# Block steps of a four-layer network: added squares and their chain one slot later, tanh of z in slots 3 and 5

## The chip, the cores and the metric

The kernel runs as one program on one core of a Trainium2 chip. The metric is the device time of the whole program in microseconds, as a median of several runs. The engines are TensorE (PE, matmuls, with weight loads as PEld), VectorE (DVE), ScalarE (ACT), GpSimd (POOL) and SyncE (SP, which here only issues DMAs).

## What is computed

The input x is (2, 64, 64, 64): two images of 64 by 64 tokens with 64 channels. Four stages each add to x what they compute from a group norm of x:

```python
x = x + _L0_conv_ref(_gn(x), 8, ...)     # pooled attention, then bilinear upsampling
x = x + _L1_conv_ref(_gn(x), ...)        # selective scan with 16 states
x = x + _L2_conv_ref(_gn(x), ...)        # two layers, each one block along rows, one along columns
x = x + _L3_conv_ref(_gn(x), ...)        # the same with other weights
```

Stages 2 and 3 are four blocks each, eight in all, and the change touches only these. One block is, for sequences of 64 tokens (xh has 8 heads of 16, Bm and Cm have 16 states, `_ssd` runs forwards and, on reversed sequences, backwards):

```python
def _ssd(xh, dt, A, Bm, Cm):
    cum = jnp.cumsum(dt * A, axis=1)
    decay = jnp.where(mask, jnp.exp(cum[:, :, None, :] - cum[:, None, :, :]), 0.0)
    scores = jnp.einsum('bln,bsn->bls', Cm, Bm)[..., None] * decay * dt[:, None, :, :]
    return jnp.einsum('blsh,bshp->blhp', scores, xh)

def _mamba2(x, Win, Wconv, bconv, dt_bias, A_log, D, gn_w, Wout):
    z, xh, Bm, Cm, dt = ...              # projections; xh, Bm, Cm through a causal conv and silu
    y = _ssd(xh, dt, A, Bm, Cm) + rev(_ssd(rev(xh), rev(dt), A, rev(Bm), rev(Cm)))
    y = y + D[None, None, :, None] * xh
    y = _rmsnorm(y.reshape(b, l, DIN) * jax.nn.silu(z), gn_w)
    return y @ Wout

xt = xt + _mamba2(_rmsnorm(xt, w), ...)
```

## The kernel before, in words

Everything stays in SBUF as 128 partitions (2 images x 64) by 4096 columns. Each engine has one instruction stream, written out by hand; the order of the text is the order on the engine, and semaphores (`sg(name)`, waited for with `wait_ge`) tie the streams together.

A block (`call`) begins with a part that norms, projects z and makes the decays, and then runs a loop over tau. A value of tau is called a slot here. The loop handles 64 products u of 128 x 512 (one for each pair of sequences), in a pipeline: in slot tau PE does the product of u = tau - 1 (`y`, L662), the second half of the decay exponent of u = tau + 2 (`decay_logs`) and the first half of that of u = tau + 3 (`distance`). These last two stand side by side and are the pair of L625 matmuls that every slot has. ACT takes, in slot tau, the exponential of u = tau + 2 (L925 or L929) and the absolute value of u = tau + 3 (L933). For u mod 8 of 2, 3 and 6 DVE does the latter instead, as a product with signs (L1473), and for u mod 8 of 0, 1 and 5 DVE multiplies the decays with the scores (L1453) and POOL only adds (L1022). For all others POOL multiplies (L1028). PE's product of u waits for POOL's `mixed`. Three PSUM banks rotate over u.

Between these steps stand the steps that come once for four or eight products. The function `every(tau, period, offset, count, moved)` says in which slot one is due: it gives i where tau = offset + period * i, and `moved` names slots for the last ones. By tau mod 8, in a group of eight products:

- PE: `project_x` in two halves (L588 and L593, slots 2 and 3, 6 and 7), `project_bc` (L606, slot 1), `scores` (L616, slot 5), `sum_squares` (L673, slot 6), `project_out` (L680, slot 0).
- ACT: tanh of x (L901, slots 0 and 4), tanh of B and C with their bias (L907 and L909, slot 3), tanh of z (L946, slots 2 and 4), the squares of the gated products (L956, slot 5), the load of the table with the logarithm (L960, slot 6), the logarithm and exponential that make the gate scale (L964 and L966, slot 7), and the load of the table with tanh (L935, slot 0).
- DVE: gating of x (L1395), of the products (`gate_y`, L1427), of z (`gate_z`, L1403, one slot behind the tanh of z: 3 and 5), of B and C (L1410, L1413, slot 4), scaling of the scores (L1420, slot 6), `scale_out` (L1435, slot 1), and in slots 7 and 0 of four groups the folding of the next block's weights (`fold_ahead`, all lines from L1083 to L1109).
- POOL: the addition of the two squares (`add_squares`, L1013), ahead of product u = 15, 23, ..., 63, and the growth of Y by the block's result (`grow`, L1009), ahead of u = 20, 28, ..., 60.

The chain of a group g is thus: squares on ACT, addition on POOL, sum over channels on PE (L673, into PSUM bank 7), logarithm and exponential on ACT, output projection on PE (L680), scaling on DVE, growth on POOL. Groups 6 and 7 have theirs behind the loop's last products, in the tail of the block.

The output projection of groups 0 to 5 writes the same bank that the sum stands in, and so it waits for the logarithm, which reads the sum:

```python
def project_out(g):
    if out_bank(g) == sum_bank(g):
        pe.wait_ge(sg("gate_log"), c * 8 + g + 1)
    pe.wait_ge(sg("gated"), c * 16 + 2 * g + 2)
```

The tanh of z also goes through bank 7, so `z_due` and the waits on `z_ready` and `scaled` keep the two uses apart. The names of the trace: `bank` is a PSUM bank, SQ, O, Z, SS, XP, `work` and `extra` are SBUF tiles, whose parts carry many things.

## Time and profile before

| | |
|---|---|
| time, median of 3 runs | 2497.51 us (2496.28 to 2503.52) |
| profiled execution, its own time | 2499.49 us |
| span of the profiled execution | 2497.6 us |
| PE busy | 1937.6 us, 78% |
| DVE busy | 1716.5 us, 69% |
| ACT busy | 1666.2 us, 67% |
| POOL busy | 1168.8 us, 47% |
| ends of the first and the last block (L1477) | 1064.7 and 2474.2 us |

The span is what the trace covers, from the first instruction to the last. The eight blocks follow one another at some 201 us each ((2474.2 - 1064.7) / 7). No engine is busy all the time; the shares are averages over stages that differ. How long something takes at one place of a block is read from the timeline, where each line has a start and a duration in us and, in brackets, how long its engine stood idle ahead of it and for whom. Durations of back-to-back instructions overlap a little, so that a step is better measured from start to start. The same slots recur eight times, and the stretches shown are of one block, that from about 1265 to 1465 us.

### The profile page before, as it was taken

The numbers are of one execution on the slowest core, as the hardware profiler recorded it, in microseconds if no ns is written. First come the engines' busy times: TensorE is split into PE (matmuls) and PEld (weight loads), VectorE is DVE, ScalarE is ACT, GpSimd is POOL, SyncE is SP. The second block draws the span as 40 slices with busy tenths as digits, with TensorE's granted clock in tenths as the row PEclk, the third lists the DMA queues.
The fourth block names the chain that finished last, engine by engine and source line by source line (L and its number), as shares of the span: only waits on it lengthen the run. The fifth ranks groups of instructions, "written<-read, shape, count | busy, mean of one in ns | idle before, by whom it ended". The sixth has DMA issues, their size and how long they took to land.

```text
span 2497.6 us, 58371 instructions
## 1 busy us (share of the span) xinstructions
PE 1937.6 (78%) x24134; PEld 979.7 (39%) x24134; DVE 1716.5 (69%) x2423; ACT 1666.2 (67%) x2731; POOL 1168.8 (47%) x922
## 2 busy tenths in 40 slices
PE   4367677676777679879869969967987996996995
PEld 3122222222222235435525535534543552553553
DVE  3488888888888767567657756756756765775663
ACT  1277667676676658757857857866775785785774
POOL 0044444444444526626616625633661661662563
PEclk7578898888988889889989979978988998997997
DMA  4000000000000021022012111102102201211111
GB/s 159 0 0 1 1 0 0 1 1 0 1 1 0 0 65 42 14 68 48 18 56 47 30 56 39 38 13 65 42 14 67 49 18 56 47 30 43 39 39 35
DMA packets 95513, 77.45 MB, mean 31 GB/s; under 512 B 65936, under 2 KB 74128, under 8 KB 94736
## 3 DMA queue, kind: packets, MB, share of 16 engines
q1 hardware_dynamic: 91984, 73.32, 11.7%
q8 instruction: 191, 3.13, 0.5%
q10 hardware_dynamic: 3264, 0.39, 0.1%
q14 instruction: 74, 0.61, 0.1%
HBM read 27.02 MB, written 11.53 MB: 15 GB/s over the span
## 4 chain that ended last, share of the span: by engine, by line
PE 47%; DVE 22%; ACT 12%; POOL 9%; issue 8%; DMA 1%; POOLq 0%; ACTq 0%; DVEq 0%; SPq 0%
PE bank L593 7%; PE bank L662 6%; PE bank L606 5%; PE bank L680 5%; PE bank L625 5%; DVE Z L1276 4%; PE bank L673 3%; PE bank L521 3%; POOL SQ L1028 3%; POOL O L1013 2%; PE bank L577 2%; ACT Z L825 2%; POOL SQ L1022 2%; ACT SS L830 2%; DVE XP L1342 2%
## 5 line engine op out<-in xcount | busy, mean ns | idle before, releaser
L984 POOL TENSOR_TENSOR Y<-Z 128x512 f32<-128x512 f32 x256 | 330.8, 1292 | 495.7 <-DVE Z L1276 327.0
L1022 POOL TENSOR_TENSOR SQ<-SQ,folded_weights 128x512 f32<-128x512 f32 x192 | 244.0, 1273 | 550.2 <-DVE SQ L1453 550.1
L1276 DVE TENSOR_TENSOR_SCAN Z<-SS,bank 128x512 f32<-128x512 f32 x256 | 309.7, 1210 | 0.5
L521 PE MATMUL bank<-Y,constants 128*128 128x512 f32 x512 | 297.6, 667 | 7.7 <-DVE bank L1284 7.6
L593 PE MATMUL bank<-folded_weights,work 128*64 128x128 f32 x4096 | 289.1, 286 | 0.0
L1028 POOL TENSOR_TENSOR SQ<-O,SQ 128x512 f32<-128x512 f32 x208 | 264.6, 1274 | 35.8 <-ACT O L929 30.1
L662 PE MATMUL bank<-SQ,work 128*32 128x64 f32 x8192 | 261.2, 228 | 0.6
L593 PEld LDWEIGHTS bank<-folded_weights,work 128*64 128x64 f32 x4096 | 227.0, 140 | 78.7 <-issue 78.7
L625 PE MATMUL bank<-SS,work 32*128 32x512 bf16 x1024 | 210.7, 391 | 60.4 <-ACT bank L933 45.0
L509 PE MATMUL bank<-work,Z 96*128 96x512 bf16 x256 | 113.6, 444 | 176.5 <-DVE Z L1276 176.5
L1395 DVE SCALAR_TENSOR_TENSOR work<-SQ,bank 64x512 f32<-64x512 f32 x256 | 175.4, 685 | 99.1 <-ACT SQ L901 97.0
L662 PEld LDWEIGHTS bank<-SQ,work 128*32 128x32 f32 x8192 | 186.6, 115 | 83.3 <-issue 76.0
L606 PE MATMUL bank<-work,folded_weights 128*32 128x512 f32 x1024 | 138.0, 658 | 91.2 <-DVE XP L1342 91.2
L662 PE MATMUL bank<-folded_weights,work 128*32 128x64 f32 x5120 | 184.3, 234 | 20.9 <-POOL SQ L1028 20.9
L1268 DVE TENSOR_TENSOR bank<-SS,bank 128x512 f32<-128x512 f32 x256 | 172.8, 681 | 32.2 <-PE bank L509 30.3
L925 ACT ACTIVATE bank<-bank 128x512 f32<-128x512 f32 x192 | 112.7, 587 | 122.7 <-PE bank L625 122.3
L933 ACT ACTIVATE bank<-bank 128x512 f32<-128x512 f32 x320 | 189.0, 591 | 0.0
L929 ACT ACTIVATE O<-bank 128x512 f32<-128x512 f32 x208 | 124.3, 598 | 90.2 <-PE bank L625 81.5
L1473 DVE TENSOR_TENSOR bank<-bank,constants 128x512 f32<-128x512 f32 x192 | 133.2, 694 | 71.1 <-PE bank L625 70.3
L1403 DVE SCALAR_TENSOR_TENSOR Z<-bank,Z 128x512 f32<-128x512 f32 x128 | 88.6, 692 | 114.7 <-ACT bank L946 112.9
L662 PEld LDWEIGHTS bank<-folded_weights,work 128*32 128x32 f32 x5120 | 115.4, 114 | 120.6 <-issue 77.9
L825 ACT ACTIVATE Z<-bank 128x512 f32<-128x512 f32 x256 | 151.0, 590 | 6.9 <-PE bank L513 5.8
(265 smaller groups left out, 3840.5 us busy)
## 6 DMA issues: line engine op xcount, KB each, us to landing
work<-XP SPq DMA_DIRECT2D x256, 134.0 KB, 2.4
decays_kept<-extra SPq DMA_DIRECT2D x24, 384.0 KB, 2.3
SS<-decays_kept SPq DMA_DIRECT2D x256, 24.0 KB
block_weights<-callw SPq DMA_DIRECT2D x8, 735.0 KB, 4.8
work<-decays_kept SPq DMA_DIRECT2D x240, 24.0 KB
Z<-state_sel SPq DMA_DIRECT2D x1, 2048.0 KB, 13.1
out<-O SPq DMA_DIRECT2D x2, 1024.0 KB, 8.5
constants<-consts SPq DMA_DIRECT2D x1, 1451.5 KB, 6.1
```

Of the source, the lines that this page charges most:

```text
L521: mm(bank[7], ident, hc[ta % 4], start=(ta % S1 == 0), stop=(ta % S1 == S1 - 1), skip_group_check=True).then_inc(sg("s1_acc"), 1)
L593: last = mm(bank[3][64 * b:64 * b + 64, 128 * j:128 * j + 128], XS[(k // 2) % 2][b][:, PADL * q + at:PADL * q + at + L], w, start=False, s ...
L606: last = mm(bank[6][32 * j:32 * j + 32, :], wbc[t][:, 32 * j:32 * j + 32], src, start=(t == 0), stop=(t == 1), tile_position=(0, 32 * j), ...
L625: return mm(bank[u % 3], LHS[r][h, 2 * a:2 * a + 128], cols[h, :, :], start=(k == 0), stop=(k == 1), tile_position=(32 * k, 0), skip_group ...
L662: last = mm(bank[4 + k % 2][32 * h4:32 * h4 + 32, a:a + 64], xs[:, 32 * h:32 * h + 32], by[:, 64 * h:64 * h + 64], start=first_ or multipl ...
L825: A(c_copy[te % 4], bank[C_BANKS[te % 2]], ACT.Copy).then_inc(sg("s1_c_copied"), 1)
L933: A(bank[u % 3], bank[u % 3], ACT.Abs).then_inc(sg("abs_by_act"), 1)
L984: g.tensor_tensor(hc[t_ % 4], hs[t_ % 4], c_copy[t_ % 4], ALU.mult).then_inc(sg("s1_hc"), 1)
L1022: g.tensor_tensor(MM[u % 3], MM[u % 3], Dhalf, ALU.add).then_inc(sg("mixed"), 1)
L1028: g.tensor_tensor(MM[u % 3].rearrange("p (h l) -> p h l", l=L), DK[u % 3].rearrange("p (h l) -> p h l", l=L), GM[(u // 8) % 2][:, 64 * (u ...
L1276: v.tensor_tensor_scan(hs[t_ % 4], decay1[t_ % 2], bank[B_BANKS[t_ % 3]], 0.0, ALU.mult, ALU.add).then_inc(sg("s1_h"), 1)
L1395: last = v.scalar_tensor_tensor(X2[k % 2].rearrange("p (n b e) -> p n b e", b=2, e=HP)[h, :, b, :], TX[h, :].rearrange("p (n e) -> p n e", ...
```

## The change

The slots by tau mod 8 of the steps above, before and now:

- PE: `sum_squares` from slot 6 to slot 7 (offset 14 to 15), `project_out` from slot 0 to slot 1 (16 to 17). In slot 1 it stands right ahead of `project_bc`.
- ACT: tanh of z from slots 2 and 4 to slots 3 and 5. The logarithm and exponential from slot 7 to slot 0, and the load of their table from slot 6 to slot 0, right ahead of the logarithm. The load of the tanh table from slot 0 to slot 1. The squares stay in slot 5.
- DVE: `gate_z` from slots 3 and 5 to slots 4 and 6, and ahead of `gate_x` and `gate_y`, `scale_out` from slot 1 to slot 2.
- POOL: the addition ahead of u = 16, 24, ..., 56 and, for groups 6 and 7, behind the last product. The growth ahead of u = 21, 29, ..., 61.

No instruction is added or taken away on any engine.

```diff
         def z_due(tau):
             m, r = divmod(tau, 8)
-            return 2 * m + (r == 4) if r in (2, 4) and 0 <= m < 8 else None
+            return 2 * m + (r == 5) if r in (3, 5) and 0 <= m < 8 else None
...
-                    for offset, work_, moved in ((16, project_out, ()), (-7, project_bc, ())):
+                    for offset, work_, moved in ((17, project_out, ()), (-7, project_bc, ())):
...
-                    for offset, work_, moved in ((-3, scores, ()), (14, sum_squares, ((6, L), (7, L + 1)))):
+                    for offset, work_, moved in ((-3, scores, ()), (15, sum_squares, ((6, L), (7, L + 1)))):
...
-                    if tau % 8 == 0 and 16 <= tau < L:
+                    if tau % 8 == 1 and 16 <= tau < L:
                         nc.scalar.preload_act_table_set(TANH_EXP)
...
-                    g = every(tau, 8, 14, NGROUP)
+                    g = every(tau, 8, 16, NGROUP, ((6, L + 2), (7, L + 3)))
                     if g is not None:
-                        nc.scalar.preload_act_table_set(LN_EXP)
-                    g = every(tau, 8, 15, NGROUP, ((6, L + 2), (7, L + 3)))
-                    if g is not None:
+                        if g < 7:
+                            nc.scalar.preload_act_table_set(LN_EXP)
                         act.wait_ge(sg("squares_psum"), c * 8 + g + 1)
...
                 for u in range(L):
-                    if u >= 15 and (u - 15) % 8 == 0:
-                        add_squares((u - 15) // 8)
-                    if u >= 20 and (u - 20) % 8 == 0:
-                        grow((u - 20) // 8)
+                    if u >= 16 and (u - 16) % 8 == 0:
+                        add_squares((u - 16) // 8)
+                    if u >= 21 and (u - 21) % 8 == 0:
+                        grow((u - 21) // 8)
...
+                add_squares(6)
                 add_squares(7)
...
                     i = z_due(tau - 1)
+                    if i is not None:
+                        gate_z(i)
                     for offset, work_, moved in ((-3, gate_x, ()), (6, gate_y, ((15, L + 1),))):
                         k = every(tau, 4, offset, 16, moved)
                         if k is not None and (k > 0 or offset != -3):
                             work_(k)
-                    if i is not None:
-                        gate_z(i)
                     ends = ((6, L + 2), (7, L + 3))
-                    for offset, work_, moved in ((17, scale_out, ends), (-4, gate_bc, ()),
+                    for offset, work_, moved in ((18, scale_out, ends), (-4, gate_bc, ()),
```

On PE, from the pair of slot 0 on, in the first group of a block that has a chain. L680 is the output projection, L662 the product, L606 the projection of B and C. Before:

```order
L625 MATMUL bank<-SS,work 128x512 [waits abs_by_dve]
L625 MATMUL bank<-SS,work 128x512 [waits multiplied]
L680 MATMUL bank<-Z,folded_weights 128x512 [waits gated,gate_log]
L680 MATMUL bank<-Z,folded_weights 128x512
L662 MATMUL bank<-SQ,work 32x64 [waits mixed,gated,x_ready]
L662 MATMUL bank<-SQ,work 32x64 x7
L625 MATMUL bank<-SS,work 128x512 [waits abs_by_dve]
L625 MATMUL bank<-SS,work 128x512 [waits multiplied]
L606 MATMUL bank<-work,folded_weights 32x512 [waits gm_ready,x_rows1]
```

Now:

```order
L625 MATMUL bank<-SS,work 128x512 [waits abs_by_dve]
L625 MATMUL bank<-SS,work 128x512 [waits multiplied]
L662 MATMUL bank<-SQ,work 32x64 [waits mixed,gated,x_ready]
L662 MATMUL bank<-SQ,work 32x64 x7
L625 MATMUL bank<-SS,work 128x512 [waits abs_by_dve]
L625 MATMUL bank<-SS,work 128x512 [waits multiplied]
L680 MATMUL bank<-Z,folded_weights 128x512 [waits gated,gate_log]
L680 MATMUL bank<-Z,folded_weights 128x512
L606 MATMUL bank<-work,folded_weights 32x512 [waits gm_ready,x_rows1]
```

The output projection moved from between two pairs to behind the second, and the two pairs have only the short product of slot 1 between them.

On ACT, from the end of slot 6 to slot 1 of the same group. L901 is the tanh of x, L956 to L966 are named above; in the changed text the logarithm is L963, its exponential L965 and its table load L961. Before:

```order
L933 ACTIVATE bank<-bank 128x512 [waits distances]
L960 ACT_TABLE_LOAD
L925 ACTIVATE bank<-bank 128x512 [waits decay_logs]
L964 ACTIVATE O<-bank,constants 128x512 [waits squares_psum]
L966 ACTIVATE O<-O 128x512 [waits gate_log]
L929 ACTIVATE SQ<-bank 128x512 [waits mixed,decay_logs]
L935 ACT_TABLE_LOAD
L901 ACTIVATE SQ<-bank 128x512 [waits x_ready,x_projected]
L929 ACTIVATE O<-bank 128x512 [waits mixed,decay_logs]
```

Now:

```order
L933 ACTIVATE bank<-bank 128x512 [waits distances]
L925 ACTIVATE bank<-bank 128x512 [waits decay_logs]
L929 ACTIVATE SQ<-bank 128x512 [waits mixed,decay_logs]
L901 ACTIVATE SQ<-bank 128x512 [waits x_ready,x_projected]
L961 ACT_TABLE_LOAD
L963 ACTIVATE O<-bank,constants 128x512 [waits squares_psum]
L965 ACTIVATE O<-O 128x512 [waits gate_log]
L929 ACTIVATE O<-bank 128x512 [waits mixed,decay_logs]
L933 ACTIVATE bank<-bank 128x512 [waits distances]
L935 ACT_TABLE_LOAD
```

The load stood ahead of slot 7's exponential; it now stands behind slot 0's exponential and tanh of x, with the logarithm right behind it.

On ACT, slots 3 to 5. Before:

```order
L946 ACTIVATE bank<-Z 128x512 [waits scaled,z_ready,z_copied]
L925 ACTIVATE bank<-bank 128x512 [waits decay_logs]
L907 ACTIVATE SQ<-bank,small 128x512 [waits bc_ready,bc_projected]
L909 ACTIVATE bank<-bank,block_weights 128x512 [waits bc_tanh]
L929 ACTIVATE O<-bank 128x512 [waits mixed,decay_logs]
L933 ACTIVATE bank<-bank 128x512 [waits distances]
L901 ACTIVATE SQ<-bank 128x512 [waits x_ready,x_projected]
L946 ACTIVATE bank<-Z 128x512 [waits scaled,z_ready,z_copied]
L929 ACTIVATE O<-bank 128x512 [waits mixed,decay_logs]
L933 ACTIVATE bank<-bank 128x512 [waits distances]
L956 ACTIVATE O<-Z 128x512 [waits squares_psum,gated]
```

Now:

```order
L925 ACTIVATE bank<-bank 128x512 [waits decay_logs]
L946 ACTIVATE bank<-Z 128x512 [waits scaled,z_ready,z_copied]
L907 ACTIVATE SQ<-bank,small 128x512 [waits bc_ready,bc_projected]
L909 ACTIVATE bank<-bank,block_weights 128x512 [waits bc_tanh]
L929 ACTIVATE O<-bank 128x512 [waits mixed,decay_logs]
L933 ACTIVATE bank<-bank 128x512 [waits distances]
L901 ACTIVATE SQ<-bank 128x512 [waits x_ready,x_projected]
L929 ACTIVATE O<-bank 128x512 [waits mixed,decay_logs]
L933 ACTIVATE bank<-bank 128x512 [waits distances]
L946 ACTIVATE bank<-Z 128x512 [waits scaled,z_ready,z_copied]
L956 ACTIVATE O<-Z 128x512 [waits squares_psum,gated]
```

Each tanh of z (L946) moved down, the first to behind slot 3's exponential, the second to behind slot 5's exponential and absolute value.

## Rows read from the trace of the kernel before

**Rows 1.** Waits over the whole span: engine and line, whom it waited for, us, times, longest.

```profile
PE bank L625 <- ACT bank L933: 45.0, 76, 0.8
PE bank L673 <- POOL O L1013: 27.7, 40, 0.8
```

**Rows 2.** Timeline of PE, one group of eight slots: start, us, engine, line, operation.

```profile
1372.88 0.47 PE L625 MATMUL bank<-SS,work 32*128 32x512 bf16 x2 [0.59 <-ACT bank L933]
...
1377.28 1.13 PE L673 MATMUL bank<-O,constants 128*128 128x512 f32 x2 [0.77 <-POOL O L1013]
...
1380.86 0.39 PE L625 MATMUL bank<-SS,work 32*128 32x512 bf16 x2
1381.17 1.98 PE L680 MATMUL bank<-Z,folded_weights 128*128 128x512 f32 x4
1383.09 0.43 PE L662 MATMUL bank<-SQ,work 128*32 128x64 f32 x16
...
1383.77 1.93 PE L606 MATMUL bank<-work,folded_weights 128*32 128x512 f32 x16
1385.52 0.41 PE L662 MATMUL bank<-SQ,work 128*32 128x64 f32 x16
...
1391.50 0.47 PE L625 MATMUL bank<-SS,work 32*128 32x512 bf16 x2 [0.59 <-ACT bank L933]
```

**Rows 3.** Timeline of ACT in slots 6 to 0 of the same group.

```profile
1376.87 1.28 ACT L960 ACT_TABLE_LOAD   x1
1379.35 0.58 ACT L925 ACTIVATE bank<-bank 128x512 f32<-128x512 f32 x1 [1.20 <-PE bank L625]
1379.84 0.68 ACT L964 ACTIVATE O<-bank,constants 128x512 f32<-128x512 f32 x1
...
1381.28 0.60 ACT L929 ACTIVATE O<-bank 128x512 f32<-128x512 f32 x1
1381.89 1.28 ACT L935 ACT_TABLE_LOAD   x1
1383.19 0.60 ACT L901 ACTIVATE SQ<-bank 128x512 f32<-128x512 f32 x1
```

**Rows 4.** Timeline of ACT in slots 2 to 4 of the same group.

```profile
1387.29 0.59 ACT L946 ACTIVATE bank<-Z 128x512 f32<-128x512 f32 x1
1388.42 0.58 ACT L925 ACTIVATE bank<-bank 128x512 f32<-128x512 f32 x1 [0.55 <-PE bank L625]
1388.92 0.68 ACT L907 ACTIVATE SQ<-bank,small 128x512 f32<-128x512 f32 x1
1389.63 0.66 ACT L909 ACTIVATE bank<-bank,block_weights 128x512 f32<-128x512 f32 x1
1390.35 0.60 ACT L929 ACTIVATE O<-bank 128x512 f32<-128x512 f32 x1
1390.85 0.59 ACT L933 ACTIVATE bank<-bank 128x512 f32<-128x512 f32 x1
```

**Rows 5.** Timeline of PE, slots 0 and 1 of the block's second group.

```profile
1325.43 0.39 PE L625 MATMUL bank<-SS,work 32*128 32x512 bf16 x2
...
1326.65 0.39 PE L625 MATMUL bank<-SS,work 32*128 32x512 bf16 x2 [0.47 <-DVE bank L1473]
```

**Rows 6.** Timeline of DVE, slot 7 of a group with weight folding.

```profile
1360.86 0.69 DVE L1473 TENSOR_TENSOR bank<-bank,constants 128x512 f32<-128x512 f32 x1
```

**Rows 7.** Timeline of ACT, POOL and PE at the block's last products.

```profile
1447.49 0.60 ACT L929 ACTIVATE SQ<-bank 128x512 f32<-128x512 f32 x1 [0.18 <-PE bank L625]
...
1449.20 1.26 POOL L1013 TENSOR_TENSOR O<-O 128x512 f32<-128x512 f32 x1 [1.02 <-ACT O L956]
...
1451.73 0.44 PE L662 MATMUL bank<-folded_weights,work 128*32 128x64 f32 x8 [2.42 <-POOL SQ L1028]
```

**Rows 8.** PE by stretches of 4 us: us, busy, granted clock, DMA share, GB/s.

```profile
1336.00:1340.00 4.00, 3.71 (x46) 0.70 0.19 41
...
1412.00:1416.00 4.00, 3.90 (x25) 0.59 0.20 43
```

## The prediction

> **What bounds the kernel now.** I read three views in this order: the total of waits, the timeline of one group of eight slots on TensorE (PE) and ScalarE (ACT), and the granted clock by stretches. A slot is one value of tau (64 and some per block, eight blocks), and slots are named below by tau mod 8. In the timeline a group of eight slots lasts from the pair of L625 matmuls in slot 5 to the next such pair, 1391.50 - 1372.88 = 18.62 us [rows 2]. PE issues almost without a break there; its only waits are 0.59 us in slot 5, for the absolute value that ACT takes (L933), and 0.77 us in slot 6, for the sum of squares on GpSimd (POOL) [rows 2]. Over the kernel these two are 45.0 and 27.7 us [rows 1]. So the group is bound by PE's order of issue plus these waits, and an engine that comes late at a PE wait lengthens it one for one. The change has to be read at PE's waits.
>
> I count from the pair in slot 5 (time 0 = 1372.88). Before, the group runs [rows 2]: sum of squares L673 at 4.40 after the wait of 0.77, pair of slot 0 at 7.98, projection L680 at 8.29, product L662 of slot 1 at 10.21, L606 at 10.89, product of slot 2 at 12.64, next pair of slot 5 at 18.62.
>
> **The sum of squares, one slot later on PE and POOL.** The addition on POOL is now behind the product of slot 7, and L673 behind slot 7's L593 instead of slot 6's. The addition's input does not come earlier, but PE reaches L673 later, so its wait of 0.77 goes; the group's other work up to slot 0 is the same, and the pair of slot 0 stands at 7.98 - 0.77 = 7.21. Such waits sum to 27.7 us in 40 times [rows 1], 3.5 us a block, of which 0.77 lies behind the last full group and is counted with the tail: **-2.7 us a block**. What is late next stands one slot on.
>
> **Slots 0 and 1 lose their cover.** L680 took 1.92 us between the pair of slot 0 and the product of slot 1. Without it, PE comes to the pair of slot 1 before VectorE has multiplied the distance that the pair of slot 0 made. The block's second group, before the projections begin, shows the bare place: 1325.43 to 1326.65 is 1.22 us from pair to pair, 0.47 of it waiting for DVE L1473 [rows 5]. The pair of slot 1 is thus at 8.43 and PE is ready for L680 at 8.43 + 0.32 = 8.75: **+0.47 us** a group.
>
> **The logarithm ahead of the projection.** L680 waits for gate_log, because the projection writes the bank that the logarithm (L964 before) reads. Before, ACT loaded the table in slot 6, where it then waited 1.20 us for PE anyway [rows 3], and L964 ended at 1380.52, 0.65 before L680. Now ACT's order in slot 0 is exponential, tanh of x, table load, logarithm. The exponential can't start ahead of the pair of slot 0: it follows it by 0.42 (1380.86 to 1381.28). From there by the rows' starts [rows 3]: 0.49 to the tanh, 0.61 to the load, 1.30 for the load (1381.89 to 1383.19), 0.68 for the logarithm. It ends at 7.21 + 0.42 + 0.49 + 0.61 + 1.30 + 0.68 = 10.71, and 0.06 later PE may start L680 (as abs, ending 1391.44, lets L625 start at 1391.50). PE was ready at 8.75: **+2.02 us** a group. Both L680 and L606 follow in one slot, 1.92 + 1.75, and the product of slot 2 stands at 14.44 instead of 12.64. Queued behind L680 are L606 and all of slot 2, so nothing on PE fills the hole. This wait exists in no row of before: its lower end is 0 (if ACT were ahead), its upper end the whole chain without overlap, 3.5 us; I take 2.02, since each link has its row.
>
> Five full groups of each block have both terms: 5 x (0.47 + 2.02) = **+12.5 us a block**. At the sixth the projection lands in the thin end of the block, counted below.
>
> **Tanh of z in slots 3 and 5.** Slot 4's exponential started at 1390.35, 0.06 after ACT's L909 ended at 1390.29 [rows 4]; PE released it at the same moment (its row names no wait). There is no slack. In slot 3 the tanh of z now stands ahead of the tanh of B and C (L907, L909), and adds an instruction whose start to start is 0.5 (L925 1388.42 to L907 1388.92). Slot 4's exponential and the absolute value behind it, on which PE waits 0.59 already, come later by 0.35 (if starts overlap as elsewhere) to 0.5: I take 0.40. It falls in all seven groups in which L907 is issued: **+2.8 us a block**. The other tanh goes from slot 4 to slot 5, ahead of the squares, where slot 5's exponential and absolute value move ahead of it: the squares end where they did (about 3.1), and the addition has a slot more. DVE's gating of z waits 0.2 longer; with it moves DVE's chain of slots 6 to 0. In four groups that chain carries weight folding: there L1473 ended at 1361.55, 7.29 after its group's start (1354.26, one period ahead of 1372.88) [rows 6]; 0.2 later that is 7.5, against PE's 7.21. My estimate for the four, from 0.05 to 0.45 each: **+0.8 us a block**.
>
> **The tail of the block.** POOL's addition for group 6 stood ahead of the last product and waited 1.02 for the squares; PE waited 2.42 for that product (1451.73) [rows 7]. It now stands behind it. The exponential was done at 1448.09, so POOL bounds next: the growth of group 5 moves from ahead of product 60 to ahead of product 61, and starts later because L680 does. Three products of about 1.25 behind it bring the last one about 1.1 earlier than before; the projections after it are bound by PE and take the same. I take **-0.9 us a block**, bounds 0 and -2.4. The table load that moves here into the tail stands before the logarithm of group 6, while PE is busy with its projections (L673 to L680): nothing.
>
> **The sum**: -2.7 + 12.5 + 2.8 + 0.8 - 0.9 = 12.5 us a block, eight blocks: +100 us. The profiled execution took 2499.5 (span 2497.6), 2 us over the median 2497.5; so 2599.5 in its frame, **2598 us** as a median.
>
> **Rivals.** *The clock falls more often.* The granted clock is 1.00 (2.4 GHz) in nearly all stretches of a block, and falls to 1.2 GHz about twice ahead of the tail: 0.70 and 0.59 over 4 us [rows 8]. That costs 0.3 x 4 = 1.2 to 0.41 x 4 = 1.6 us each. What PE did before the second was a wait of 0.59 and small matmuls; now there will be 1.0 us of wait in slot 5 and 2.5 in slots 0 and 1. Each further fall a block is +1.2 to 1.6, x 8 = 10 to 13 us. Against it: groups with both old waits ran at 1.00 mostly. With three more a block: 2635. The Trainium skill, "TensorE: Matmul & The Clock Gate", section "A second HAM failure mode: psum-queue depth-cycling", says that frequent short idles between groups of matmuls make the clock go to and fro; that speaks for this rival.
>
> *A load in a chain costs more than 1.30.* In rows 3 the next activation starts 1.30 after the load's start, but the load stood apart from any PE wait. If another 1.4 were needed before the logarithm, 5 x 1.4 x 8 = +56: 2654. The Trainium skill, "ScalarE: Activation LUTs", section "What ACT_TABLE_LOAD costs", states a drain of about 1380 ns on top of the load's 1283; the row shows the 1283 and no drain behind it, so by the row this is unlikely.
>
> *Faster.* The place is L680 in slot 1: if ACT's logarithm ended by 8.75 there, if DVE's L1473 were done too and the tanh of z found room in slot 3, only the removed waits would count: -2.7 - 0.9 = -3.6 us a block, 2469 us. It decides at 2.0 us of lead on ACT, which has none, since its slot 0 starts with an exponential that PE releases. *No effect* would need the load hidden (-1.3), as a load run ahead in ACT's idle time of slot 7, and the tanh free as well; what is left would be 5 x 1.2 - 3.6 + 0.8 = 3.2 us a block, still 2523, so real sameness needs more than that.
>
> **How the numbers follow.** Forecast mechanism with the clock about as before, 2575 to 2622: 0.58. More clock falls, 2622 to 2670: 0.22. Load dearer: 0.03. Smaller penalty (part of the wait covered), 2506 to 2575: 0.08. Faster by over 0.3%: 0.05; within 0.3%, about what a measurement of this kernel can tell from no change: 0.04. Slower by over 0.3%: 0.91. The range of 8 in 10 reaches from 2560 (the tanh free, -22, and the tail at its lower bound, -12) to 2655 (four to five more falls, or the dearer load).
>
> **What would show it.** In the changed profile: PE L680 waiting for ACT's logarithm 40 times or more with about 2.0 us; PE L673 with hardly any wait; PE L625 waiting for DVE L1473 about 0.5 in slot 1; the wait for L933 grown from 0.59 to about 1.0; groups of 20.7 to 21 us. If L680 shows no wait, the central term is wrong; if its wait is right and the time is beyond 2622, the clock's row tells why.

## The result and the profile after

| | before | after |
|---|---|---|
| time, median of 4 runs of each | 2497.17 us | 2709.86 us (2707.66 to 2712.89) |
| ratio, 95% interval | | 1.085 (1.082 to 1.087) |
| span of the profiled execution | 2497.6 us | 2705.9 us |
| mean granted clock of PE | 0.881 | 0.851 |
| PE busy | 1937.6 us | 2045.5 us |

The change makes the kernel 213 us slower. I forecast 100 us, and the time lies far above the range of 2560 to 2655.

The row of the engines in the profile after has busy time, share of the span and instructions. PE's instructions are no more than before, yet it was busy for 108 us longer:

```profile
PE 2045.5 (76%) x24134; PEld 1024.0 (38%) x24134; DVE 1690.5 (62%) x2423; ACT 1662.6 (61%) x2731; POOL 1174.4 (43%) x922
```

The waits of the changed kernel over its span (engine and line, whom it waited for, us, times, longest) that answer to [rows 1]:

```profile
PE bank L680 <- ACT O L963: 93.3, 48, 2.0
PE bank L625 <- ACT bank L933: 64.0, 72, 1.0
PE bank L625 <- DVE bank L1473: 30.7, 72, 0.7
```

The third wait was 9.6 us in 24 times before. The wait of L673 for POOL is nearly gone (27.7 to 3.4 us), the wait for the absolute value grew from 45.0 to 64.0, and the projection waits for the logarithm, 1.94 us each. That is the mechanism that I forecast.

The timeline of PE in the changed kernel, for one group, as [rows 2] of before:

```profile
1433.82 0.47 PE L625 MATMUL bank<-SS,work 32*128 32x512 bf16 x2 [0.97 <-ACT bank L933]
1434.24 1.15 PE L616 MATMUL bank<-extra,work 32*64 32x64 f32 x32
...
1436.21 1.70 PE L593 MATMUL bank<-folded_weights,work 128*64 128x128 f32 x16
...
1440.67 1.13 PE L673 MATMUL bank<-O,constants 128*128 128x512 f32 x2
...
1442.31 0.39 PE L625 MATMUL bank<-SS,work 32*128 32x512 bf16 x2
...
1443.53 0.39 PE L625 MATMUL bank<-SS,work 32*128 32x512 bf16 x2 [0.47 <-DVE bank L1473]
1445.87 2.92 PE L680 MATMUL bank<-Z,folded_weights 128*128 128x512 f32 x4 [1.96 <-ACT O L963]
1448.72 2.63 PE L606 MATMUL bank<-work,folded_weights 128*32 128x512 f32 x16
...
1453.97 1.09 PE L593 MATMUL bank<-folded_weights,work 128*64 128x128 f32 x16
...
1457.52 0.47 PE L625 MATMUL bank<-SS,work 32*128 32x512 bf16 x2 [0.97 <-ACT bank L933]
```

From pair to pair the group lasts 23.70 us, not 20.7 to 21. The three waits, 0.97, 0.47 and 1.96, are the forecast ones. What is new stands in the second column. The same matmuls of L593 take 1.70 in slot 6 and 1.09 two rows from the end; L680 takes 2.92 where it took 1.98, L606 2.63 where it took 1.93 [rows 2]. These are matmuls at the lower clock.

The chain on ACT in the same group, as [rows 3]:

```profile
1442.73 0.60 ACT L929 ACTIVATE O<-bank 128x512 f32<-128x512 f32 x1 [2.66 <-PE bank L625]
1443.23 0.59 ACT L901 ACTIVATE SQ<-bank 128x512 f32<-128x512 f32 x1
1443.84 1.28 ACT L961 ACT_TABLE_LOAD   x1
1445.13 0.69 ACT L963 ACTIVATE O<-bank,constants 128x512 f32<-128x512 f32 x1
```

PE's pair of slot 0 (1442.31) releases the exponential at 1442.73; tanh of x, load and logarithm follow without a break, the logarithm ends at 1445.82 and L680 starts at 1445.87. So every link of the chain is within 0.01 us of the forecast.

The same group by stretches of 1 us (columns as in [rows 8]) shows the clock:

```profile
1435.00:1436.00 1.00, 1.00 (x33) 1.00 0.18 37
1436.00:1437.00 1.00, 1.00 (x13) 0.77 0.21 29
...
1439.00:1440.00 1.00, 1.00 (x8) 0.52 0.30 50
1440.00:1441.00 1.00, 1.00 (x15) 1.00 0.02 3
...
1444.00:1445.00 1.00, 0.00 (x0) 1.00 0.58 129
1445.00:1446.00 1.00, 0.13 (x1) 1.00 0.04 11
1446.00:1447.00 1.00, 1.00 (x3) 0.89 0.00 0
1447.00:1448.00 1.00, 1.00 (x3) 0.50 0.00 0
...
1450.00:1451.00 1.00, 1.00 (x12) 0.90 0.00 0
```

The clock goes from 2.4 to 1.2 GHz twice in the group. The first low stretch, from 1436 to 1440 (0.50 or little over in between), follows the pair that had waited 0.97 us; the second begins within a microsecond of the projection's start behind its wait of 1.96, and has the rest of the projection and most of L606 in it.

**The account.** I measured each block in pieces, between the scores (L616) of its eight groups, as means in us. They are of eight blocks; those of the last column are of six, since the last block has no next one and the step from stage 2 to stage 3 (56.9 and 57.2 us) is left out:

| kernel | 1st to 2nd | 2nd to 3rd | five full groups | tail, to L1477 | L1477 to the next first L616 |
|---|---|---|---|---|---|
| before | 13.69 | 15.34 | 94.80 | 34.09 | 41.12 |
| after | 14.08 | 15.95 | 117.60 | 35.99 | 41.54 |
| difference | +0.39 | +0.61 | +22.80 | +1.90 | +0.42 |

The sum is 26.1 us a block, 209 for eight, and the spans differ by 208.3. The 40 full groups of the changed kernel last 23.5 to 23.8 us in 36 cases and 22.1 in four; those of before 18.6 in 26 cases and 19.4 to 20.9 in the others. How much of the 22.8 is wait and how much is clock can't be read from these two kernels alone. The experiments separate them.

### The profile page after: what moved, and what is told of

It is laid out like the page before. It is cut to its first block, busy times and chain, and to the rows that moved or that the text cites. A ratio compares the mean times of both kernels' runs of the same rounds, so it can differ in the third digit from the quotient of the medians.

```text
span 2705.9 us, 58371 instructions
## 1 busy us (share of the span) xinstructions
PE 2045.5 (76%) x24134; PEld 1024.0 (38%) x24134; DVE 1690.5 (62%) x2423; ACT 1662.6 (61%) x2731; POOL 1174.4 (43%) x922
## 4 chain that ended last, share of the span: by engine, by line
PE 51%; ACT 19%; DVE 19%; issue 7%; POOL 3%; DMA 1%; ACTq 0%; POOLq 0%; DVEq 0%; SPq 0%
PE bank L593 9%; PE bank L680 6%; PE bank L662 6%; PE bank L625 6%; PE bank L606 5%; DVE Z L1276 4%; PE bank L673 3%; PE bank L521 3%; ACT L961 3%; PE bank L616 2%; PE bank L577 2%; ACT SS L830 2%; ACT Z L825 2%; DVE XP L1342 2%; DVE bank L1268 2%
## 5 line engine op out<-in xcount | busy, mean ns | idle before, releaser
L1473 DVE TENSOR_TENSOR bank<-bank,constants 128x512 f32<-128x512 f32 x192 | 134.1, 699 | 332.5 <-PE bank L625 332.4
L593 PE MATMUL bank<-folded_weights,work 128*64 128x128 f32 x4096 | 323.2, 308 | 0.0
L593 PEld LDWEIGHTS bank<-folded_weights,work 128*64 128x64 f32 x4096 | 255.4, 154 | 88.7 <-issue 88.7
L625 PE MATMUL bank<-SS,work 32*128 32x512 bf16 x1024 | 216.5, 404 | 95.1 <-ACT bank L933 64.0
L662 PE MATMUL bank<-SQ,work 128*32 128x64 f32 x8192 | 266.8, 231 | 4.0 <-POOL SQ L1021 3.1
L680 PE MATMUL bank<-Z,folded_weights 128*128 128x512 f32 x256 | 184.6, 868 | 93.3 <-ACT O L963 93.3
L606 PE MATMUL bank<-work,folded_weights 128*32 128x512 f32 x1024 | 150.9, 712 | 91.2 <-DVE XP L1342 91.2
L662 PEld LDWEIGHTS bank<-SQ,work 128*32 128x32 f32 x8192 | 189.8, 117 | 69.8 <-issue 54.5
L662 PE MATMUL bank<-folded_weights,work 128*32 128x64 f32 x5120 | 189.9, 239 | 9.5 <-POOL SQ L1027 9.5
L1395 DVE SCALAR_TENSOR_TENSOR work<-SQ,bank 64x512 f32<-64x512 f32 x256 | 175.5, 685 | 33.0 <-ACT SQ L901 23.3
L1027 POOL TENSOR_TENSOR SQ<-SQ 128x512 f32<-128x512 f32 x112 | 142.3, 1271 | 114.7 <-ACT SQ L929 67.9
L1435 DVE TENSOR_TENSOR O<-bank,O 128x512 f32<-128x512 f32 x64 | 44.3, 692 | 211.6 <-PE bank L680 146.6
```

Of the source, the lines that this page charges most:

```text
L593: last = mm(bank[3][64 * b:64 * b + 64, 128 * j:128 * j + 128], XS[(k // 2) % 2][b][:, PADL * q + at:PADL * q + at + L], w, start=False, s ...
L606: last = mm(bank[6][32 * j:32 * j + 32, :], wbc[t][:, 32 * j:32 * j + 32], src, start=(t == 0), stop=(t == 1), tile_position=(0, 32 * j), ...
L625: return mm(bank[u % 3], LHS[r][h, 2 * a:2 * a + 128], cols[h, :, :], start=(k == 0), stop=(k == 1), tile_position=(32 * k, 0), skip_group ...
L662: last = mm(bank[4 + k % 2][32 * h4:32 * h4 + 32, a:a + 64], xs[:, 32 * h:32 * h + 32], by[:, 64 * h:64 * h + 64], start=first_ or multipl ...
L680: last = mm(bank[out_bank(g)], wog[hd], Z2[:, TOK * hd + BANK * g:TOK * hd + BANK * g + BANK], start=(hd == 0), stop=(hd == 1))
L1027: g.tensor_tensor(MM[u % 3].rearrange("p (h l) -> p h l", l=L), DK[u % 3].rearrange("p (h l) -> p h l", l=L), GM[(u // 8) % 2][:, 64 * (u ...
```

## The experiments

Two theories stood at the start. **Clock:** the waits are as forecast, 2.06 to 2.12 us a group, and the rest is half-speed stretches that the waits bring about. **Dearer chain:** the hole or the moved instructions cost more than their waits show. The clock theory can be tried without touching the waits' causes: let PE do something useless while it waits. If the time falls although PE has more to do, it was the clock.

### e3_filler: the change, with two more projections inside the hole

```diff
                 def project_out(g):
+                    if g < 6:
+                        pe.wait_ge(sg("gm_ready"), c * 8 + g + 2)
+                        for hd in range(2):
+                            mm(bank[6], wog[hd], Z2[:, TOK * hd + BANK * g:TOK * hd + BANK * g + BANK],
+                               start=(hd == 0), stop=(hd == 1))
```

The added matmuls write a bank that nobody reads before it is written anew.

> The changed kernel with added work: ahead of each L680 of groups 0 to 5, PE does the same two projections once more into PSUM bank 6, which is free there and is overwritten by L606 next; nobody reads them. They take 1.9 us at full clock and lie in the hole in which L680 waits 1.96 us for the logarithm. Theory (the hole itself makes the clock fall behind it): L680 and L606 run at full clock, a group is 1.5 us shorter although PE does more, 22.2 us, the time falls by 6 x 1.5 x 8 = 72 us to about 2638 us. Rival (the falls come at a rhythm of their own, or from elsewhere): the time stays at 2710 us or grows, since filler at half clock takes 3.8 us and pushes L680 back by 1.9 us.

Measured: 2603.41 us, ratio to before 1.041 (1.039 to 1.043), so 106 us less than the change, with more work on PE. Span and granted clock of its core:

```profile
core 0: 2600.3 us, clock 0.892
```

PE at the hole (L679 is the added projection, L685 the real one), and by 1 us:

```profile
1434.51 0.39 PE L625 MATMUL bank<-SS,work 32*128 32x512 bf16 x2 [0.70 <-DVE bank L1478]
1434.82 1.98 PE L679 MATMUL bank<-Z,folded_weights 128*128 128x512 f32 x4
1436.64 1.96 PE L685 MATMUL bank<-Z,folded_weights 128*128 128x512 f32 x4
```

```profile
1434.00:1435.00 1.00, 0.49 (x3) 1.00 0.94 214
1435.00:1436.00 1.00, 1.00 (x3) 1.00 0.76 178
1436.00:1437.00 1.00, 1.00 (x3) 1.00 0.00 0
```

The real projection starts as late as it would with the hole, and takes 1.96 instead of 2.92. 27 of the 40 groups last 20.7 us: the length of the changed group without a fall is thus **20.69**, 2.06 above before's 18.63. Four more, of 21.3 us, have no fall either; in them DVE also folds weights, and PE waits 1.44 us for DVE in slot 1. I had expected one fall to stay, the one in slot 6; in these 31 groups it went too, though its wait was not filled. So a fall does not depend on the wait ahead of it alone: filling the hole, which lies in the group before, took most of them away.

### e2_tanh_only: before, with the tanh of z in slots 3 and 5

```diff
-            return 2 * m + (r == 4) if r in (2, 4) and 0 <= m < 8 else None
+            return 2 * m + (r == 5) if r in (3, 5) and 0 <= m < 8 else None
...
                     i = z_due(tau - 1)
+                    if i is not None:
+                        gate_z(i)
...
-                    if i is not None:
-                        gate_z(i)
```

> The kernel before with one part of the change alone: tanh of z in slots 3 and 5, its gating on DVE in slots 4 and 6. Term of the prediction: the wait of L625 for ACT in slot 5 grows from 0.59 to about 1.0 in seven groups, 2.8 us a block, 2519 us, with the clock as before. Theory of the clock (the longer wait in slot 5, with the small matmuls about it, is enough to make it fall in slot 6 of each group): half speed in slot 6 costs 1.5 us, of which the wait of 0.77 for the addition takes up half, so a group is about 19.8 us and the time about 2540 us. Rival (the fall in slot 6 needs the later parts of the change): 2519 us and no more falls than before.

Measured: 2558.65 us, 1.024 (1.020 to 1.029), granted clock 0.860. One of the forecast's smaller terms, +2.8 us a block, costs 7.3 us a block when it stands alone. The waits of this kernel say that the wait is as forecast, 0.91 us on average in place of 0.59:

```profile
PE bank L625 <- ACT bank L933: 65.3, 72, 1.0
```

Its full groups last 19.1 us in 20 cases and 19.5 to 21.1 in the other 20. 19.09 - 18.63 = 0.46 is the price of the moved tanh in a group (0.40 forecast).

### e6_tanh_filled: e2 with one unread matmul in slot 5

```diff
+                    if tau % 8 == 5 and 0 < tau < L - 8:
+                        pe.wait_ge(sg("multiplied"), c * multiplied_until(L - 1) + multiplied_until(tau))
+                        for _ in range(1):
+                            mm(bank[(tau + 3) % 3], wog[0], xn_group(0), start=True, stop=True)
```

It stands ahead of the pair, where PE waits for the absolute value, and writes 512 columns into a bank that the pair then overwrites.

> The kernel with the tanh of z alone moved (2559 us, groups of 19.07 us without a fall and up to 21.1 with one), with added work: in slot 5 of seven groups PE multiplies one tile of 512 columns into the bank that the next distance overwrites, about 0.96 us, inside its wait of 0.97 for the absolute value; nobody reads it. Theory (the clock falls for want of PE's activity about that wait): the falls in the loop go, all groups are 19.1 us, and the time is that of the term without the clock, 8 x 7 x 0.45 = 25 us over the kernel before, less what before itself loses to falls: 2505 to 2520 us. Rival (the falls come at their own rhythm, whatever PE does there): as many falls as without the filler, 2559 us or above.

Measured: 2514.42 us, 1.0044 (1.0029 to 1.0059); all 40 groups last 19.1 us.

```profile
core 0: 2513.3 us, clock 0.893
```

One matmul that does nothing takes 44 us out of e2. By pieces of a block (as in the account, us):

| kernel | 1st to 2nd | 2nd to 3rd | five full groups | tail | head |
|---|---|---|---|---|---|
| before | 13.69 | 15.34 | 94.80 | 34.09 | 41.12 |
| e2_tanh_only | 14.07 | 17.08 | 98.45 | 35.14 | 42.16 |
| e6_tanh_filled | 14.08 | 15.57 | 95.49 | 33.78 | 42.08 |

Of e2's excess, the longer wait by itself is 0.38 + 0.23 + 5 x 0.46 = 2.9 us a block, 23 us. In the pieces up to the tail e2 has another 1.51 (17.08 - 15.57) and 3.00 (98.45 - 5 x 19.09) by the clock, where before has 94.80 - 5 x 18.63 = 1.65; that is 2.9 a block more, 23 us again, and e2's tail adds 1.05 a block, 8 us, which the filler also takes back. The head (from L1477 to the next first L616) is 1.0 longer in both kernels, so slot 5's falls are not its cause.

One thing more stands in the waits of e6: PE still waits 1.02 us for POOL ahead of L673 in slot 6 (49.0 us in 48 times), and no full group has a fall. A wait of this length does not bring one by itself.

### e5_chain_only: the change, with the tanh of z as before

```diff
-            return 2 * m + (r == 5) if r in (3, 5) and 0 <= m < 8 else None
+            return 2 * m + (r == 4) if r in (2, 4) and 0 <= m < 8 else None
...
                     i = z_due(tau - 1)
-                    if i is not None:
-                        gate_z(i)
...
+                    if i is not None:
+                        gate_z(i)
```

`gate_z` stands behind `gate_x` and `gate_y` again.

> The changed kernel with the tanh of z back in slots 2 and 4 and its gating in slots 3 and 5, so the chain's move alone. Theory: the hole ahead of L680 stays at about 2 us, the wait in slot 5 is 0.59 again. Without any fall of the clock a group is 20.2 us; the hole makes the clock fall, 1.5 us each. If one fall a group is left (the one behind the hole): 21.7 us a group, about 2620 us. If both stay (the hole alone makes both): 23.2 us, about 2685 us.

Measured: 2655.22 us, 1.061 (1.059 to 1.063), granted clock 0.863, between the two expectations. The projection waits 90.1 us in 48 times. The groups come in three lengths, and the starts of the scores show two of them, 1242.34 - 1218.87 = 23.47 with two falls and 1393.33 - 1372.98 = 20.35 with none:

```profile
1218.87 1.15 PE L616 MATMUL bank<-extra,work 32*64 32x64 f32 x32
1242.34 1.15 PE L616 MATMUL bank<-extra,work 32*64 32x64 f32 x32
...
1372.98 1.15 PE L616 MATMUL bank<-extra,work 32*64 32x64 f32 x32
1393.33 1.15 PE L616 MATMUL bank<-extra,work 32*64 32x64 f32 x32
```

24 groups are of the longest kind (23.3 to 23.6), 8 in the middle (21.7 to 22.0) and 8 of the shortest. The steps give 1.5 us a fall. The shortest is 20.33 - 18.63 = +1.70, by the forecast 0.47 + 2.02 - 0.77 = 1.72. So the chain alone, with the old wait of 0.59 in slot 5, already makes two falls in most groups.

### e4_sum_only: before, with addition and sum one slot later

```diff
-                    for offset, work_, moved in ((-3, scores, ()), (14, sum_squares, ((6, L), (7, L + 1)))):
+                    for offset, work_, moved in ((-3, scores, ()), (15, sum_squares, ((6, L), (7, L + 1)))):
...
-                    if u >= 15 and (u - 15) % 8 == 0:
-                        add_squares((u - 15) // 8)
+                    if u >= 16 and (u - 16) % 8 == 0:
+                        add_squares((u - 16) // 8)
...
+                add_squares(6)
                 add_squares(7)
```

The logarithm, its loads and the projection stay where they were before.

> The kernel before with two parts of the change alone: POOL's addition one product later and PE's sum L673 in slot 7 instead of 6. The loads, the logarithm in slot 7, the projection in slot 0, the growth and the tanh of z stay where they were. Theory (the wait of 0.77 at L673 is real and goes, the tail's last product comes earlier, and the projection still covers slot 0 to 1; the logarithm now waits for L673 and ends about when PE comes to L680, wait under 0.2): a group 17.9 us instead of 18.62, the block's tail 1 to 2 us shorter, together 4.5 to 5.5 us a block, about 2458 us. Rival (the logarithm comes late, as in the change, and PE waits at L680 instead of at L673): 2490 to 2500 us.

Measured: 2455.09 us, 0.981 (0.980 to 0.983), a gain of 1.9%. PE waits for the logarithm nowhere and for the addition hardly at all (0.6 us in all); a full group, from the pair of slot 5 to the next, 1186.52 - 1168.73 = 17.79:

```profile
1168.73 0.47 PE L625 MATMUL bank<-SS,work 32*128 32x512 bf16 x2 [0.59 <-ACT bank L933]
...
1174.22 1.12 PE L673 MATMUL bank<-O,constants 128*128 128x512 f32 x2
...
1175.86 0.39 PE L625 MATMUL bank<-SS,work 32*128 32x512 bf16 x2
1176.18 1.99 PE L680 MATMUL bank<-Z,folded_weights 128*128 128x512 f32 x4
...
1186.52 0.47 PE L625 MATMUL bank<-SS,work 32*128 32x512 bf16 x2 [0.59 <-ACT bank L933]
```

Here the whole gain of the change is had without its costs: L680 keeps slot 0, where it covers DVE's multiplication for slot 1, and ACT has the logarithm done in time, since it loaded the table in slot 6. The tail is 2.4 us shorter as well (31.65 for 34.09). 11 groups still have one fall, 19.29 - 17.78 = 1.5 us.

### e7_sum_filled: e4 with an unread matmul of 256 columns in slot 5

The filler is that of e6, half as wide, since this wait is 0.59 us:

```diff
+                    if tau % 8 == 5 and 0 < tau < L - 8:
+                        pe.wait_ge(sg("multiplied"), c * multiplied_until(L - 1) + multiplied_until(tau))
+                        for _ in range(1):
+                            mm(bank[(tau + 3) % 3][:, 0:256], wog[0], XP3[:, 0:4, 3:3 + L], start=True, stop=True)
```

> The kernel with the addition and the sum alone moved (2455 us, groups of 17.78 us without a fall, 19.29 with one), with the same kind of filler, 256 columns, about 0.48 us, inside the wait of 0.59 in slot 5. Theory: the remaining one or two falls a block in the loop go, 1.5 us each, groups all 17.8 us, 2430 to 2445 us. Rival: the filler does not fit or the falls are not tied to it: 2455 us or above.

Measured: 2433.57 us, 0.972 (0.970 to 0.974), all 40 groups at 17.8. This version beats both kernels, and the change by 276 us.

```profile
core 0: 2430.0 us, clock 0.892
```

### e1_load_apart: the load out of the chain

The change, but ACT loads the logarithm's table in slot 7, and takes logarithm and exponential of the gate in slot 0 ahead of the tanh's load and of tanh of x:

```diff
-                    if tau % 8 == 1 and 16 <= tau < L:
+                    if tau % 8 == 0 and 16 <= tau < L:
+                        make_gate(tau // 8 - 2)
                         nc.scalar.preload_act_table_set(TANH_EXP)
...
+                    if tau % 8 == 7 and 15 <= tau < L - 8:
+                        nc.scalar.preload_act_table_set(LN_EXP)
```

`make_gate` holds the waits, the logarithm (L917) and its exponential (L919).

> The changed kernel, but the load of the logarithm's table stands at the end of ACT's slot 7, and the logarithm and its exponential in slot 0 ahead of the tanh table's load and the tanh of x. PE and POOL are as in the changed kernel. Theory (the load in the chain opens a hole of 1.96 us ahead of L680, and this hole makes the clock fall behind it): L680 waits under 0.3 us, the fall behind it is gone, the fall in slot 6 stays; a group of eight slots goes from 23.7 to about 20.3 us, the time to about 2560 us. Rival A (the clock falls because the new order as a whole keeps PE less busy, not because of the hole): both falls stay, group 21.8, 2620 us. Rival B (both falls hang on the hole): group 18.9, about 2500 us.

Measured: 2564.91 us, 1.025 (1.022 to 1.028). The wait of L680 is gone from the list. ACT of this kernel from the load in slot 7 to the logarithm in slot 0:

```profile
1379.67 1.28 ACT L970 ACT_TABLE_LOAD   x1
1382.95 0.60 ACT L939 ACTIVATE O<-bank 128x512 f32<-128x512 f32 x1 [2.00 <-PE bank L625]
1383.45 0.68 ACT L917 ACTIVATE O<-bank,constants 128x512 f32<-128x512 f32 x1
```

The load costs nothing there, for ACT waits 2.00 us for PE behind it. The groups without a fall last 18.8 to 19.0, so that load and order alone make up 20.7 - 18.9 = 1.8 us a group. The time is the one expected, and so is the kind of fall that stays: 19 groups last 20.2 us, with one fall in slot 6. What remains against before is the tanh of z, the wait for DVE in slot 1, and falls in 26 of 40 groups.

### e10_apart_filled: e1 with e6's filler

The diff is e6's, laid on e1.

> The kernel with the table load and the logarithm set apart (2565 us, groups of 18.96 to 21.7 us) and the same filler in slot 5. Theory: no fall is left in the loop and every group is 18.9 to 19.0 us; what the change costs without the load in its chain and without the clock is then 18.95 - 18.63 a group and 0.4 in each of the two short groups, less what the tail gives: 2500 to 2520 us. Rival (the short waits of slot 1 for DVE's signs also make it fall): groups of 20.2 remain, 2540 us or above.

Measured: 2501.71 us, 0.9987 (0.9977 to 0.9997), granted clock 0.893. 33 groups last from 18.8 to 19.0, six 19.64 and one 21.25; only the last has a fall. Almost without falls, this order takes as long as the old one with its falls: what the tanh of z and the slot-1 wait cost, the sum of squares and the tail (32.53) give back.

The seven longer groups are one in each block but the last: the one in which DVE has most of the folding. There PE waits 1.43 us for L1484 (L1473 of before) in slot 1, where it waits 0.46 without folding, and the group is 19.64 - 18.78 = 0.86 longer:

```profile
1369.63 0.39 PE L625 MATMUL bank<-SS,work 32*128 32x512 bf16 x2 [1.43 <-DVE bank L1484]
```

The other folding groups are up to 0.2 longer.

### e9_slot5_filled: the change with e6's filler

The diff is again e6's, now laid on the change: the wait in slot 5 is filled and the hole is not.

> The changed kernel with the filler of 512 columns in the wait of slot 5 (0.97 us), the hole ahead of L680 left open. Two falls a group cost it 3 us (23.7 against 20.7). Theory (each wait makes its own fall): the fall in slot 6 goes, the one behind the hole stays, a group is 22.2 us, about 2640 us. Rival A (the hole makes both, as the filler in the hole took away both): both stay, 23.7 us, 2710 us. Rival B (either filler alone is enough to keep the clock): 20.7 us, about 2590 us.

Measured: 2640.38 us (2630.14 to 2663.81), 1.056 (1.050 to 1.061). The sum is as expected, but by luck, for its parts are not: 22 groups have one fall (22.1 to 22.3), five have two, and 13 have none (20.7). All the falls lie behind the hole. The 12 groups whose hole is 1.96 us all have one. The other 28 are those with folding, in which DVE's wait in slot 1 is longer (0.60 to 1.44) and the hole shorter by as much (1.82 to 0.99); 13 of them have no fall. The stretch from a hole of 1.72 us on:

```profile
1441.00:1442.00 1.00, 0.00 (x0) 1.00 0.00 0
...
1443.00:1444.00 1.00, 1.00 (x3) 0.69 0.08 16
1444.00:1445.00 1.00, 1.00 (x5) 0.50 0.00 0
```

### e8_tail_load: the change with group 6's load taken out of the tail

```diff
+                    if tau == L - 2:
+                        nc.scalar.preload_act_table_set(LN_EXP)
...
-                        if g < 7:
+                        if g < 6:
                             nc.scalar.preload_act_table_set(LN_EXP)
```

> The changed kernel with the table load for the logarithm of group 6 back ahead of the loop's end (tau 62), where it was before. Theory (in the tail the load delays the gate of group 6, and with it the sum of group 7, which waits for DVE's scaling): the tail behind the last L616 is 0.7 to 1.3 us shorter than the 36.0 us of the changed kernel, 6 to 10 us in all, about 2702 us. Rival (PE's projections hide it, as the prediction had it): no difference, 2710 us.

Measured: 2701.14 us (two runs), 1.079 (1.077 to 1.081). The tail is 35.58 us for 35.99, so the load costs 0.4 us a block there, not the nothing of the forecast and not the 0.7 to 1.3 expected here; it does not explain the tail. The 0.4 make 3 us of the 9 by which the time is below the change's. The largest other part is in the full groups, which this edit does not touch (116.95 for 117.60 a block).

## Why the prediction was wrong

The direction and the mechanism were right, the size was not: +213 us measured, +100 forecast. **The step that failed is the clock**: the sum has no term for further falls, that is, it puts them at nothing. "Forecast mechanism with the clock about as before" got the chance 0.58 and the clock rival 0.22, with three further falls a block, five at most.

**The clock term.** Without a fall a group of the change lasts 20.69 (e3) and one of before 18.63; with its falls the mean is 117.60 / 5 = 23.52 against 94.80 / 5 = 18.96. The clock thus takes 2.83 us a group instead of 0.33, and the difference of 2.5 is 12.5 us a block, **100 us** in eight. The rival had the price of one fall right (1.2 to 1.6; 1.5 measured) and its number wrong: not three more a block, but by this price nearly two in each of the five full groups, where before had one in a third of them. (In before most falls lengthened their group by only 0.75 to 0.95, since PE's wait of 0.77 for POOL took up part of it.) My argument against it was that "groups with both old waits ran at 1.00 mostly". That they did, but the waits of 0.77 and 0.59 stood four slots apart and were short. I priced a wait that grows from 0.59 to 0.97 at its growth; e2 and e6 show that this growth of 0.3 to 0.4 us, 23 us in all, brought about 31 us more by the clock. The sign was in the profile: with a fall in 14 of its 40 full groups the old kernel stood at the edge already, and [rows 8] showed a wait of 0.59 ahead of one. A count of all groups by length, instead of two stretches, would have told me so.

The Trainium skill, "TensorE: Matmul & The Clock Gate", section "A second HAM failure mode: psum-queue depth-cycling", says that frequent short idles between groups of matmuls make the clock go to and fro. The runs agree, and more strongly than I gave it credit for: waits of 0.97 and 1.96 us in a group of 23.7 us, and two falls in it.

**The mechanism in full groups.** 20.69 - 18.63 = 2.06 us a group, by the forecast's terms 0.47 + 2.02 - 0.77 + 0.40 = 2.12. Term by term: the logarithm's wait 2.02 forecast, 1.96 measured; DVE's L1473 in slot 1, 0.47 and 0.47; tanh of z 0.40, as 0.97 - 0.59 = 0.38; the wait of L673 gone, as said. Five groups and eight blocks make 82 us of the 208.

**The removed wait** was also mis-sized in the credit: I took 2.7 us a block from the total of waits. Groups without a fall had the full 0.77 in all five, 3.85 a block.

**Folding.** I gave it 0.8 us a block. In the change it adds nearly nothing, since the chain sets the group: in e9 a longer wait for DVE (up to 1.44) takes as much off the hole, and the group stays at 20.7. Where no hole is left it does cost: in e10 0.86 us in one group of a block, and 0.03 to 0.2 in three more, 1.2 us in all.

**The tail.** -0.9 forecast, +1.9 measured, the wrong sign. In part it is the load that I set at nothing, 0.4 by e8. The rows show it: PE waits for the scaled output of group 6 before it can sum group 7,

```profile
1528.19 2.08 PE L673 MATMUL bank<-O,constants 128*128 128x512 f32 x2
...
1531.54 1.28 ACT L961 ACT_TABLE_LOAD   x1
1532.83 0.69 ACT L963 ACTIVATE O<-bank,constants 128x512 f32<-128x512 f32 x1
...
1534.27 0.69 DVE L1435 TENSOR_TENSOR O<-bank,O 128x512 f32<-128x512 f32 x1 [5.47 <-ACT O L965]
...
1535.11 1.10 PE L673 MATMUL bank<-O,constants 128*128 128x512 f32 x2 [0.43 <-DVE O L1435]
```

From sum to sum that is 1535.11 - 1528.19 = 6.92 us, for 1459.27 - 1452.74 = 6.53 before. The rest lies ahead of these sums: from the last L616 to the sum of group 6 this tail takes 1528.19 - 1503.55 = 24.64, before took 1452.74 - 1429.93 = 22.81. It is the clock again. Slot 7 of both tails, before first, has the same matmuls at 2.4 and at 1.2 GHz:

```profile
1435.89 1.09 PE L593 MATMUL bank<-folded_weights,work 128*64 128x128 f32 x16
1509.51 1.97 PE L593 MATMUL bank<-folded_weights,work 128*64 128x128 f32 x16
```

Before has a low stretch in its tail too, but it begins later, some 12 to 14 us behind L616, and partly covers PE's waits there (L673 of group 6 took 2.07 us at 1452.74). e3, which fills the last hole, has a tail of 33.59, shorter than before's 34.09; the six of its eight tails without a fall right behind L616 take 21.3 to 21.7 to the sum of group 6. The forecast of the tail was thus near the mark for a clock that does not fall there; that is shown for e3 and argued for the change.

**Slots ahead of the full groups and the block's head.** The tanh of z in the first two groups was forecast at 0.8 and measured at 0.39 + 0.61 = 1.0. Of the 0.61, 0.38 is the clock, for in e6, e9 and e10 this second piece is 15.57, 0.23 above before's. The head, from L1477 to the next first L616, is 0.42 us longer (3 us in all), and no term had it. Most of that is one head of the six, behind the third block: 41.7 for 39.8, with PE at 1.2 GHz for some 19 us of it and not 13, by the granted clock in stretches of 2 us. The head is also 42.1 in e5 and 42.2 in e7, which share no edit with each other but the later addition and sum, and in e2, which lacks that; why the clock stays low for longer there is open.

**The other rivals.** A dearer load: no. The logarithm started 1445.13 - 1443.84 = 1.29 us after the load's start, directly in PE's chain. The Trainium skill, "ScalarE: Activation LUTs", section "What ACT_TABLE_LOAD costs", states a drain of about 1380 ns on top; no row here shows one, and the measurement decides. Faster: no, but e4 shows what my faster rival (2469) had missed, that the gain needs only the sum moved and not the rest of the chain: 2455.

**What stays open.** Why the slot-6 fall went away in 31 groups of e3 whose slot-5 wait was not filled, and why 13 of the 28 folding groups of e9, with holes of 0.99 to 1.82, had no fall and the other 15 did. A hole of 1.96 does not decide it either: it brought a fall in all 12 such groups of e9, but two groups of e5 had that hole and none. What decides in a single group I can't say.

## What to carry to other kernels

Where matmuls run almost without a break, price a new wait on PE at its length plus the chance of a fall at each place that it recurs, and take that chance from the lengths of all recurrences, not from one. A chain that reads a bank must be done before the bank's next writer comes up on PE. So put the reader's preparation (here a table load) into idle time ahead of it, and move only the link that was late: the sum of squares alone gives 1.9% (e4), where the whole chain costs 6.1% (e5). If a wait can't be removed, a matmul that nobody reads inside it is a cheap trial, for the profile tells at once whether the wait or the clock behind it was the cost.

## What was new of the hardware

A wait that grows from 0.59 to 0.97 us in a stream that is otherwise full costs as much or more by the clock (31 us) than by itself (23 us). A fall costs about 1.5 us in groups of 18 to 24 us (17.78 to 19.29, 20.33 to 21.8 to 23.47), and less where PE would have waited behind it (0.75 to 0.95 in most cases of before). One unread matmul of 256 or 512 columns in that wait kept every full group of two kernels at its shortest length (e6, e7) and 39 of 40 in a third free of a fall (e10), so that more work on PE took less time. And a fall isn't tied to the one wait ahead of it: in e3 it stayed away in 31 groups that still had the wait of 0.97, and in e6 PE waited 1.02 us in slot 6 of every full group without one.
